# Four graph layers on eight cores: short early reads of three inputs on ScalarE's queue, and another order of the first pair's work

## The diff under test

The first two products of pair 0 and what leads to them are placed differently; ScalarE's queue gets three transfers at the start of its program, of the first 8 values (32 bytes) of each of 128 rows of weight block 0, of Wv and of the adjacency of pair 0, into a scratch tile that nobody reads (SyncE waits for them at its end). On VectorE pair 0's two shifts now stand ahead of pair 1's statistics. On ScalarE both of pair 0's roundings stand ahead of pair 1's normalisation and of the weights. On TensorE pair 1's turn comes right behind the scores, then `w2` of pair 0, then the constant. `w2` of pair 0 uses banks 0 and 1, not 4 and 5, and the constant bank 2, not 0. The dummies are 22, where they were 28.

```diff
 PE_ORDER = {
-    "turn0": [(0, 1), 4, 14, 15, 27, 31, 54, 55],
+    "turn0": [(0, 1), 3, 14, 15, 27, 31, 54, 55],
     "score": [2],
-    "sconst": [3],
-    "w2": [5, 6, 18, 19, 34, 37, 67, 68],
+    "w2": [4, 6, 18, 19, 34, 37, 67, 68],
+    "sconst": [5],
 ACT_ORDER = {
-    "h0": [(0, 1), 3, 20, 23, 38, 42, 62, 76],
-    "h0hi": [(2, 7), 8, 25, 27, 46, 49, 78, 86],
-    "whi": [(4, 5), 9, 12, 39, 40, 72, 97],
-    "uhi": [6],
+    "h0": [(0, 1), 4, 20, 23, 38, 42, 62, 76],
+    "h0hi": [(2, 3), 8, 25, 27, 46, 49, 78, 86],
+    "whi": [(5, 6), 9, 12, 39, 40, 72, 97],
+    "uhi": [7],
 DVE_ORDER = {
-    "stats0": [(0, 1), 6, 22, 25, 35, 36, 47, 49],
-    "aggr0": [(2, 3), 8, 23, 26, 39, 40, 80, 88],
-    "vare0": [(4, 5), 9, 24, 30, 41, 42, 83, 96],
-    "shift0": [(7, 10), 11, 27, 33, 45, 46, 92, 107],
-    "h0lo": [(12, 16), 18, 37, 38, 71, 76, 122, 135],
-    "wlo_d": [(13, 14), 19, 20, 66, 68, 113, 147],
-    "ulo": [15],
+    "stats0": [(0, 1), 8, 22, 25, 35, 36, 47, 49],
+    "aggr0": [(2, 3), 9, 23, 26, 39, 40, 80, 88],
+    "vare0": [(4, 5), 10, 24, 30, 41, 42, 83, 96],
+    "shift0": [(6, 7), 11, 27, 33, 45, 46, 92, 107],
+    "h0lo": [(12, 13), 18, 37, 38, 71, 76, 122, 135],
+    "wlo_d": [(14, 15), 19, 20, 66, 68, 113, 147],
+    "ulo": [16],
 BANK = {
-    "sconst": [0],
+    "sconst": [2],
-    "w2": [(4, 5), (2, 3), (6, 7), (4, 5), (2, 3), (6, 7), (2, 3), (0, 1)],
+    "w2": [(0, 1), (2, 3), (6, 7), (4, 5), (2, 3), (6, 7), (2, 3), (0, 1)],
-WARM_UPS = {('turn0', 0): 16, ('turn0', 1): 2, ('score', 0): 6, ('turn0', 2): 2, ('w2', 0): 2}
+WARM_UPS = {('turn0', 0): 16, ('turn0', 1): 1, ('score', 0): 2, ('turn0', 2): 0, ('w2', 0): 3}
+        touched = sb("touched", [P, 3, 8])
+        touches = [sem(f"touches{n}") for n in range(3)]
@@ block.sync, at the end
+            for touch in touches:
+                sp.wait_ge(touch, 16)
@@ block.scalar, ahead of all its steps
+            for n, source in enumerate((w[0], wv_t.rearrange("p c o -> p (c o)"), adj[0].rearrange("p b n -> p (b n)"))):
+                act.dma_start(touched[:, n, :], source[:, 0:8]).then_inc(touches[n], 16)
```

## The computation

```python
h = jnp.maximum(_layernorm(x), 0.0)
# layer 0: Xw = h @ Wv + bv; e = leaky_relu(sj + si + ab), 0.2; T = adj*exp(e) / (rowsum + 1e-12)
#          x += relu(sum over k of (T^k h) @ Wk[k] + bk[k]), k = 0, 1, 2
# layer 1: x += relu(concat(h, (adj @ h) / max(deg, 1e-6)) @ W.T)
# layer 2: x += relu(D^-1/2 (adj + I) D^-1/2 @ h @ kernel + bias)
# layer 3: s = (h @ w) @ a; A = exp(leaky(8 tanh((s_i + s_j)/8), 0.1)) * adj
#          A = A / rowsum(A) * rowsum(adj); x += A @ h @ w
```

## The kernel as it stood

| | |
|---|---|
| median of 3 runs | 153.71 us (153.67 to 154.08) |
| the profiled execution's own time | 153.93 us |
| its span, slowest core (all cores) | 152.2 us (150.4 to 152.2) |
| TensorE busy | 145.1 us, 95% of the span |
| VectorE busy | 109.3 us, 72% |
| ScalarE busy | 98.9 us, 65% |
| GpSimd busy | 57.3 us, 38% |
| granted TensorE clock, all cores | 0.999 to 1.0 |

### Its profile

How to read it: one execution, slowest core, us unless ns; L and a number is a source line. 1 busy time by engine, 2 the same in 40 slices (tenths; PEclk the granted TensorE clock), 3 DMA queues, 4 the chain that set the end, 5 groups by cost and what they waited for, 6 DMA issues and landing times. The chain is left out here.

```text
span 152.2 us, 3270 instructions; the slowest of 8 cores (150.4 to 152.2 us)
## 1 busy us (share of the span) xinstructions
PE 145.1 (95%) x906; PEld 129.1 (85%) x906; DVE 109.3 (72%) x432; ACT 98.9 (65%) x234; POOL 57.3 (38%) x121
## 2 busy tenths in 40 slices
PE   7789999999999999999999999999979998989992
PEld 7689888988898888888999888889868797879991
DVE  1445768199594315394866989958899899899892
ACT  3085797579865962923897767578947588377840
POOL 3220120301601691038993018721824643425220
DMA  5799992000000000000000000000000002002264
GB/s 103 178 328 273 219 307 82 2 0 4 0 0 0 2 6 0 0 0 0 6 0 0 2 0 4 0 0 0 0 2 4 2 2 69 0 0 75 69 207 138
DMA packets 6253, 7.94 MB, mean 52 GB/s; under 512 B 726, under 2 KB 4188, under 8 KB 6236
## 3 DMA queue, kind: packets, MB, share of 16 engines
q1 hardware_dynamic: 6092, 7.62, 17.3%
q10 hardware_dynamic: 144, 0.13, 0.3%
HBM read 5.65 MB, written 2.10 MB: 51 GB/s over the span
## 5 line engine op out<-in xcount | busy, mean ns | idle before, releaser
L410 POOL TENSOR_TENSOR rstd<-var_eps,minus_half 128x2 f32<-128x2 f32 (+1 forms) x35 | 23.7, 683 | 75.1 <-DVE var_eps L672 75.0
L484 ACT ACTIVATE h_of<-xs,shift,rstd 128x256 f32<-128x256 f32 x48 | 26.1, 597 | 12.0 <-DVE shift L677 10.4
L661 DVE BATCH_NORM_STATS2 stats<-xs 128x6 f32<-128x256 f32 x64 | 23.5, 412 | 5.2 <-DMA xs<-in_x 5.2
L710 DVE SCALAR_TENSOR_TENSOR xs<-banks,xs 128x512 f32<-128x512 f32 x16 | 10.9, 687 | 10.4 <-PE banks L976 5.6
L848 PE MATMUL banks<-wts_hi,agg_hi 128*128 128x256 f32 x48 | 14.4, 300 | 0.2 <-DVE agg_lo L734 0.2
L848 PE MATMUL banks<-wts_hi,agg_lo 128*128 128x256 f32 x48 | 13.5, 281 | 0.0
L848 PE MATMUL banks<-wts_lo,agg_hi 128*128 128x256 f32 x48 | 13.5, 281 | 0.0
L848 PE MATMUL banks<-wts_hi,h2t_hi 128*128 128x512 f32 x32 | 13.0, 407 | 0.0
L848 PE MATMUL banks<-wts_hi,h2t_lo 128*128 128x512 f32 x32 | 12.6, 395 | 0.0
L848 PE MATMUL banks<-wts_lo,h2t_hi 128*128 128x512 f32 x32 | 12.6, 395 | 0.0
L855 PE MATMUL banks<-ident,h_of 128*128 128x128 f32 x64 | 9.5, 275 | 2.3 <-ACT h_of L484 1.4
(11 more groups left out here) (116 smaller groups left out, 406.6 us busy)
## 6 DMA issues: line engine op xcount, KB each, us to landing
xs<-in_x SPq DMA_DIRECT2D x7, 256.0 KB, 6.4
wts<-in_w SPq DMA_DIRECT2D x7, 256.0 KB, 8.6
out<-xs SPq DMA_DIRECT2D x7, 256.0 KB, 2.2
adj_sb<-in_adj SPq DMA_DIRECT2D x8, 128.0 KB, 7.7
xs<-in_x SPq DMA_DIRECT2D x2, 128.0 KB, 2.6
wv_t_sb<-in_wv_t SPq DMA_DIRECT2D x1, 256.0 KB, 5.1
w_att_t_sb<-in_w_att_t SPq DMA_DIRECT2D x1, 256.0 KB, 8.3
gcn_bias_row<-in_b_gcn SPq DMA_DIRECT2D x1, 128.0 KB, 6.8
```

The source lines that it names most:

```text
L410: pool.tensor_tensor(rstd[:, s, p, lo:hi], var_eps[:, s, p, lo:hi], minus_half[:, 0:hi - lo], ALU.pow)\
L484: last = act.activation(h_of[s][:, p % RING, b, :], xs[:, p, b, :], ACT.Relu, bias=shift[:, s, p, b:b + 1], scale=scale[:, p, b:b + 1])
L661: last = dve.bn_stats(stats[:, s, p, b, :], xs[:, p, b, :])
L710: dve.scalar_tensor_tensor(out=xs[:, p, lo:hi, :], in0=change, scalar=0.0, in1=xs[:, p, lo:hi, :], op0=ALU.max, op1=ALU.add).then_inc(done ...
```

## Measured

The kernel became slower: 157.68 us median of four runs (156.07 to 158.61) where the kernel before, timed with it, took 153.9 us (153.67 to 154.14). That is 2.5% more (157.68 / 153.9). In every recorded execution of the changed kernel the granted clock falls in two to four cores, and in none of the kernel before. A fifth recorded execution, which is not in the median of four, took 155.94 us; with it the median is 156.92 us.

A forecast was written before the change was run, and what follows sets the result against it. TensorE, busy for 145.1 of 152.2 us, was taken as the bound. w2's 1.85 us gain minus about 0.7 given back at w10 left 1.15: 153.71 - 1.15 = 152.6 us, range 151.6 to 153.8.

The forecast's parts named there:

- The dummies saved lie inside this gain: On TensorE ahead of w2: the dummies saved are part of w2's 1.85 us gain and are not added.
- strongest way to slower: Loads: 384 packets delay x of both pairs and block 0 about 2 us, w10 still waits; about 154.6 us; slower 0.13.
- the term for w10: Pair 0's w10 waits for the scores' copy to free banks 0 and 1, starts near 15.1 us, returning about 0.7.
- A start of the real products that comes earlier should carry through to the end: TensorE, busy 145.1 of 152.2 us: an earlier start shortens the whole, unless w10's start or the loads take it back.
- a gain of 1.85 us: TensorE's first w2 product, pair 0: starts near 11.4 us instead of 13.26, gaining 1.85 us.
- I count nothing for them: Short reads on ScalarE's queue: 384 added packets, either paying first access to weights earlier or delaying x; counted as nothing.

## Review

### Why the prediction was wrong

**The outcome and its main cause.** Forecast were 152.6 us and a gain; measured were 157.68 us, a loss of 3.8 us against the 153.9 us of the kernel before. The main cause is TensorE's clock. With six dummies fewer and the new order, TensorE is idle for part of 8 to 11.5 us while it waits for h of pair 1 (1.30 us on the slowest core) or for Wv, and the granted clock then falls from 1.00 to 0.50, 2.4 to 1.2 GHz. Counting as fallen a core whose mean clock is under 0.995, this happened in 18 of 40 recorded cores, at least two in every execution. With the 28 dummies put back and nothing else changed it happened in 0 of 32, and the kernel took 154.38 us, where the kernel before beside it took 153.72: of the loss of 3.8 us 0.7 is left, so about 3.1 are the clock. The 157.68 and the 154.38 us are medians of four executions each; with the fifth recorded one (155.94 us) the loss is 3.0 us and the clock's part 2.4.

**What a fall costs.** On a core with a mean clock of 0.989 the lower clock held from 11.4 to 14.8 us. On that core the first matmul of w10, the second product, started 6.17 us behind w2, the first, where 4.85 is usual at full clock, 1.3 us lost. On the slowest core, at 0.967, it held from 12 to past 22 us: 7.57 us from w2 to w10, and 137.35 us behind w10 instead of 136.0, together 4.1 us. The time is that of the slowest of eight cores, and with 45% of the cores falling no recorded execution was spared. The Trainium skill, page "TensorE: Matmul & The Clock Gate", section "What's actually happening", says that the throttled level is the default, and that it is the engine's own activity which lifts it. The trace agrees: 0.50 behind 0.08 and 0.62 us of work in two consecutive microseconds, 1.00 throughout where dummies fill them.

**"The dummies saved lie inside this gain": the step that failed.** As a term of busy time this was right: with the six dummies back in the new order the cores that kept the clock had the same span, 152.35 us. But the step counted dummies as busy time alone and put everything else that they do at nothing. They also kept the clock, and losing it cost about 3.1 us of the 3.8. Nothing in the forecast had a price for that; neither had its strongest way to slower, which spoke of the packets of the short reads.

**The clock is not the whole miss.** With the clock kept, the new order with the reads still took 154.38 us, 1.8 over the forecast and 0.4% slower than the kernel before, where a gain of 1.15 us was forecast. Its main parts are the term for w10 and the short reads, both below.

**"A start of the real products that comes earlier should carry through to the end": right.** Behind w10's first matmul come 135.9 to 136.1 us before and after, on every full-clock core.

**w2's start, "a gain of 1.85 us": right for the stretch ahead of it, wrong for the start.** From pair 1's statistics to w2 the time fell from 6.83 to 4.97 us, 1.86. But w2's start moved only from 12.6 to 11.8 us (medians of the eight cores), because x of pair 1 was taken up at 6.8 us instead of 5.7 in the profiled execution. The stretch has two sources that overlap: the new order with all 28 dummies brought it to 5.4 us, 22 dummies in the old order to 5.51.

**w10 gives back "about 0.7", by waiting for banks 0 and 1: the term was mis-sized and its cause was wrong.** w10 came 4.8 us behind w2 instead of 3.0, so 1.8 us were given back, the whole gain. The scores' copy that frees the banks did end near 15.0 us, as forecast (14.3 to 15.7 on the full-clock cores), but w10 came only 1.8 us behind it. The main cause was the scores' constant, which the prediction did not mention: its matmuls stand between the two w2 products (0.8 us), and its copy on VectorE was left ahead of pair 1's remainder (the low part of h after rounding, which needs no constant), so that w2 of pair 1 waited 0.95 us for it. With that copy moved behind the remainder w10 came 4.18 us behind w2 and the median span of the cores that kept the clock fell from 152.35 to 151.3 us. With the constant back behind the scores, and 28 dummies, w10 came 3.4 to 3.6 us behind w2, 0.4 to 0.6 more than before. Whether that rest is the wait for banks 0 and 1 is not shown.

**The short reads, "I count nothing for them": a miss.** Alone in the kernel before they cost 0.25%, 0.4 us. Taken out of the changed kernel they gave 0.65 us on the full-clock cores, and the clock fell in 14 of 88 cores instead of 18 of 40, so that the median came down by 2.5 us to 155.20. No product started earlier by them: alone in the kernel before, they left w2 at 12.6 us and w10 at 15.7 (15.6 without). By what way they cost time is not settled: a later x of pair 1 shows in one pair of profiles and not in the other. They add 432 packets, not the 384 of the forecast.

**The sum at full clock.** 1.86 us gained, 1.8 given back and 0.65 for the reads make a loss of about 0.6 us; the full-clock spans show 0.85 (151.5 to 152.35).

**What stays open.** The clock also fell in 5 of 80 cores of the kernel with 28 dummies and the constant back behind the scores, whose profiled execution shows none falling and TensorE busy for all of 8 to 11.5 us. So 28 dummies do not keep the clock in every order, and 0 of 32 does not exclude a rare fall. Whether the six dummies are all needed, or only those ahead of the scores, was not tried.

### What to carry to other kernels

- Before dummies are taken out, look at what TensorE does in their place: if it waits for a load or for another engine, the busy time saved can be paid back in clock. Judge such a change by the clock of all cores over several executions, since the slowest of eight cores sets the time.
- When a step is moved in one engine's list, find it in every other list. A reader of it that keeps its old place holds up all that stands behind it, and no semaphore needs to say so.
- When two changes are made at once, run each alone: here each alone saved 1.3 to 1.4 us of a stretch and both together 1.86, and the fewer dummies took the clock in the old order and in the new one, where the new order with all dummies had kept it in 32 of 32 cores.
- Measure a gain between two events of the same path (here from the statistics of pair 1 to w2, 6.83 to 4.97 us) beside the absolute start, which also holds the scatter of the loads.

### What the runs showed of the hardware

The clock's fall varied from execution to execution: with 22 dummies in the old order the kernel had none to three fallen cores in each of ten executions, and the stretch at the lower clock was 3.4 us on one core of the changed kernel and about 10 on another. It needed no long idle stretch. On core 0 of the changed kernel the pieces of idle time ahead of the fall were short ones:

```profile
9.06 1.02 PE L825 MATMUL banks<-small_sb,wv_t_sb 128*128 128x2 f32 x8 [0.88 <-DMA wv_t_sb<-in_wv_t]
10.45 0.65 PE L862 MATMUL banks<-ident,h_of 128*128 128x128 f32 x4 [0.36 <-ACT h_of L488]
```

With 0.88 and 0.36 us of idle time between 8 and 11.5 us its mean clock was 0.69 in the twelfth microsecond and 0.50 in the next. Nor did a longer idle stretch always bring a fall. On core 5 of the old order with 22 dummies TensorE waited 1.41 us, and the core kept a mean clock of 1.000:

```profile
9.09 0.41 PE L855 MATMUL banks<-ident,h_of 128*128 128x128 f32 x2 [1.41 <-ACT h_of L484]
```

With TensorE busy at the full rate on all eight cores, from 30 to 100 us, every core of the changed kernel was granted 1.00 all the time.
